# GpSimd's additions in pieces of 256 columns, and a transposition moved within the keys pass

## The edit

The four additions and multiplications of POOL in the feed-forward pass, each one instruction over 2 x 512 columns, become four instructions over 256 columns (by tile and half of the columns, Q = 256), with one semaphore increment at the end of the last. In the keys pass the job turn_x 1 (the second half of the transposed input) moves on PE from the end of a group's list to the second place of the next group's; PE's kv and proj change places, and the lists of the other engines are put in another order. The head on PE loses its last turn_x.

```diff
-PE_KEYS_END = (("keys", "proj", 0, -2), ("keys", "kv", 0, -3), ("keys", "k", 0, -1), ("keys", "kv", 1, -3),
+PE_KEYS_END = (("keys", "kv", 0, -3), ("keys", "turn_x", 1, -1), ("keys", "proj", 0, -2), ("keys", "k", 0, -1), ("keys", "kv", 1, -3),
...
-        PE_BODY = [("kv", 0, -1), ("proj", 0, 0), ("k", 0, 1), ("kv", 1, -1), ("k", 1, 1), ("kv", 2, -1), ("q", 0, 1),
-                   ("proj", 1, 0), ("turn_k", 0, 1), ("kv", 3, -1), ("q", 1, 1), ("turn_k", 1, 1), ("v", 0, 1),
-                   ("fold", 0, -1), ("turn_x", 0, 2), ("v", 1, 1), ("turn_x", 1, 2)]
-        DVE_BODY = [("top", 0, 0), ("kv", 0, -1), ("kv", 1, -1), ("stats", 0, 2), ("kv", 2, -1), ("sq", 0, 1),
-                    ("top", 1, 0), ("turn_k", 0, 1), ("pk", 0, 0), ("pk", 1, 0), ("pk", 2, 0), ("kv", 3, -1),
-                    ("turn_k", 1, 1), ("sq", 1, 1), ("pk", 3, 0), ("pk", 4, 0), ("pk", 5, 0), ("turn_x", 0, 2),
-                    ("v_out", 0, 1), ("pk", 6, 0), ("v_out", 1, 1), ("turn_x", 1, 2), ("pk", 7, 0)]
+        PE_BODY = [("kv", 0, -1), ("turn_x", 1, 1), ("kv", 1, -1), ("proj", 0, 0), ("k", 0, 1), ("k", 1, 1),
+                   ("kv", 2, -1), ("q", 0, 1), ("proj", 1, 0), ("turn_k", 0, 1), ("kv", 3, -1), ("q", 1, 1),
+                   ("turn_k", 1, 1), ("v", 0, 1), ("fold", 0, -1), ("turn_x", 0, 2), ("v", 1, 1)]
+        DVE_BODY = [("kv", 0, -1), ("top", 0, 0), ("stats", 0, 2), ("kv", 1, -1), ("kv", 2, -1), ("top", 1, 0),
+                    ("turn_k", 0, 1), ("pk", 0, 0), ("pk", 1, 0), ("kv", 3, -1), ("turn_k", 1, 1), ("pk", 2, 0),
+                    ("pk", 3, 0), ("pk", 4, 0), ("sq", 0, 1), ("sq", 1, 1), ("v_out", 0, 1), ("pk", 5, 0),
+                    ("turn_x", 0, 2), ("pk", 6, 0), ("v_out", 1, 1), ("turn_x", 1, 2), ("pk", 7, 0)]
         ACT_BODY = [("k", 0, 1), ("exp", 0, 0), ("exp", 1, 0), ("exp", 2, 0), ("exp", 3, 0), ("k", 1, 1),
-                    ("hi", 0, 0), ("hi", 1, 0), ("hi", 2, 0), ("norm", 0, 2), ("q", 0, 1), ("turn_k", 0, 1),
-                    ("hi", 3, 0), ("exp", 4, 0), ("exp", 5, 0), ("turn_k", 1, 1), ("exp", 6, 0), ("q", 1, 1),
-                    ("hi", 4, 0), ("fold", 0, -1), ("hi", 5, 0), ("hi", 6, 0), ("turn_x", 0, 2), ("v_out", 0, 1),
+                    ("hi", 0, 0), ("norm", 0, 2), ("turn_k", 0, 1), ("hi", 1, 0), ("q", 0, 1), ("hi", 2, 0),
+                    ("exp", 4, 0), ("q", 1, 1), ("turn_k", 1, 1), ("hi", 3, 0), ("hi", 4, 0), ("exp", 5, 0),
+                    ("v_out", 0, 1), ("fold", 0, -1), ("hi", 5, 0), ("exp", 6, 0), ("turn_x", 0, 2), ("hi", 6, 0),
                     ("exp", 7, 0), ("v_out", 1, 1), ("turn_x", 1, 2), ("hi", 7, 0)]
-        POOL_BODY = [("whole", 0, 1), ("z", 0, 0), ("stats", 0, 2), ("z", 1, 0), ("z", 2, 0), ("z", 3, 0),
+        POOL_BODY = [("whole", 0, 1), ("stats", 0, 2), ("z", 0, 0), ("z", 1, 0), ("z", 2, 0), ("z", 3, 0),
...
-        SP_BODY = [("x", 0, 2), ("whole", 0, 1), ("sums", 0, -1), ("q", 1, 1), ("norm", 0, 2)]
+        SP_BODY = [("x", 0, 2), ("whole", 0, 1), ("sums", 0, -1), ("norm", 0, 2), ("q", 1, 1)]
...
-            run(pe, do, PE_BODY)
+            run(pe, do, PE_BODY, HEAD[:-1])
...
-                    pool.tensor_tensor(yb[:, :, :], y[:, :, :], bias2[:, :].unsqueeze(1).broadcast_to([P, TG, D]),
-                                       ALU.add).then_inc(yb_ready, 1)
+                    for t in range(TG):
+                        for d in range(2):
+                            cols = slice(d * Q, (d + 1) * Q)
+                            last = pool.tensor_tensor(yb[:, t, cols], y[:, t, cols], bias2[:, cols], ALU.add)
+                    last.then_inc(yb_ready, 1)
```

More of the change, by code:

```diff
@@ L506, in keys_pass, with run @@
                 ("turn_x", 0, 1), ("turn_x", 1, 1)]
-        def run(eng, do, order):
+        def run(eng, do, order, head=HEAD):
             def body(g, b, i):
@@ L516, in body @@
                     do(job, n, g + lead, b + own_b if own_b else b, own_i)
-            for job, n, g in HEAD:
+            for job, n, g in head:
                 do(job, n, g, 0, g)
@@ L1682, in do @@
                     wait(pool, done, g)
-                    pool.tensor_tensor(yb[:, :, :], y[:, :, :], bias2[:, :].unsqueeze(1).broadcast_to([P, TG, D]),
-                                       ALU.add).then_inc(yb_ready, 1)
+                    for t in range(TG):
[3 more added lines that the diff above has]
+                    last.then_inc(yb_ready, 1)
                 if job == "end":
                     pool.wait_ge(base_ready, g + 1)
-                    pool.tensor_tensor(x_in[:, :, :], x_in[:, :, :], offset[:, :].unsqueeze(1).broadcast_to([P, TG, D]),
-                                       ALU.add).then_inc(offsets, 1)
+                    for t in range(TG):
+                        for d in range(2):
+                            cols = slice(d * Q, (d + 1) * Q)
+                            last = pool.tensor_tensor(x_in[:, t, cols], x_in[:, t, cols], offset[:, cols], ALU.add)
+                    last.then_inc(offsets, 1)
                     norm.invert(pool, g)
@@ L1691, in do @@
                     pool.wait_ge(normed, TG * g + TG)
-                    pool.tensor_tensor(yb[:, :, :], yb[:, :, :], gain[:, :].unsqueeze(1).broadcast_to([P, TG, D]),
-                                       ALU.mult).then_inc(gained, 1)
+                    for t in range(TG):
+                        for d in range(2):
+                            cols = slice(d * Q, (d + 1) * Q)
+                            last = pool.tensor_tensor(yb[:, t, cols], yb[:, t, cols], gain[:, cols], ALU.mult)
+                    last.then_inc(gained, 1)
                     pool.wait_ge(gained, g + 1)
                     pool.wait_ge(offsets, g + 1)
-                    pool.tensor_tensor(x_in[:, :, :], yb[:, :, :], x_in[:, :, :], ALU.add).then_inc(done, 1)
+                    for t in range(TG):
+                        for d in range(2):
+                            cols = slice(d * Q, (d + 1) * Q)
+                            last = pool.tensor_tensor(x_in[:, t, cols], yb[:, t, cols], x_in[:, t, cols], ALU.add)
+                    last.then_inc(done, 1)
             def rest():
```

## The computation

```python
xn = layernorm(x)
# Performer attention, in batches of 4 x 2048 rows of xn's shape
pq, pk = phi(q * scale), phi(k * scale)      # phi = exp(u @ omega - |u|^2/2 - max) / sqrt(M) + 1e-6
kv, z  = sum_s pk^T v, sum_s pk
h      = (pq kv / pq z) @ wo
y      = layernorm(xn + h) * ln1_g + ln1_b
h2     = gelu(y @ w1 + b1) @ w2 + b2
attn   = layernorm(y + h2) * ln2_g + ln2_b
# gated block on the row and the row before it
r      = sigmoid(mix_r(xn) @ W_r)
ffn    = r * (relu(mix_k(xn) @ W_k)^2 @ W_v)
out    = x + attn + ffn
```

## Where the time went without the edit

| What | us |
| --- | --- |
| time, median of 3 (3558.0 to 3565.6) | 3559.73 |
| profiled execution, its own time | 3562.16 |
| its span | 3560.4 |
| PE busy in the span | 3455.1 (97%) |
| DVE, ACT, POOL busy | 2618.3, 1960.4, 1415.5 |
| keys, 100 to 450 us: PE, DVE, ACT, POOL busy of 350 | 344.13, 265.92, 259.95, 177.82 |
| keys, 200 to 1000 us: PE waits for ACT keys_kv_out (L709) | 11.2, 24 times, longest 0.5 |
| feed-forward, 2200 to 2800 us: PE, DVE, POOL busy of 600 | 589.09, 442.55, 144.97 |
| feed-forward, 2800 to 3500 us: PE, DVE, POOL busy of 700 | 686.12, 514.97, 178.29 |
| POOL L1683, L1687, L1692, L1696 (1024 columns), 29 each in 2200 to 3500 us, mean | 2.46, 2.39, 2.41, 2.74 |

### Its profile

The page is one execution under the profiler, slowest core; times in us unless marked ns, Lnnn a source line. Parts: engine busy times, 40 slices in busy tenths (PEclk is TensorE's granted clock), DMA queues, the critical chain, the costliest instruction groups (busy, mean ns, idle before and its releaser), DMA issues.

```text
span 3560.4 us, 77429 instructions
## 1 busy us (share of the span) xinstructions
PE 3455.1 (97%) x29993; PEld 3154.0 (89%) x29993; DVE 2618.3 (74%) x4718; ACT 1960.4 (55%) x4239; POOL 1415.5 (40%) x983
## 2 busy tenths in 40 slices
PE   7999999999899999999999999999999999999998
PEld 6888888888788888888888889999999999999998
DVE  5877777777767778777777776777777777777777
ACT  5777777777556666666666654333334333333333
POOL 3555454544435454545454533222222222222222
PEclk9999999999899999999999999999999999999999
DMA  3222222222223323232333255344434444444443
GB/s 108 90 81 72 75 76 92 75 79 69 93 94 101 114 89 121 83 124 92 112 101 110 91 164 190 139 143 143 143 139 143 143 143 142 143 143 143 143 142 119
DMA packets 195356, 409.84 MB, mean 115 GB/s; under 512 B 27440, under 2 KB 52528, under 8 KB 194992
## 3 DMA queue, kind: packets, MB, share of 16 engines
q1 hardware_dynamic: 194992, 404.89, 33.5%
HBM read 292.50 MB, written 112.33 MB: 114 GB/s over the span
## 4 chain that ended last, share of the span: by engine, by line
PE 45%; DVE 16%; issue 4%; ACT 4%; POOL 2%; DMA 2%; SPq 0%; DVEq 0%; POOLq 0%; ACTq 0%
PE attend_gated L175 19%; PE ffn_hidden L175 11%; PE attend_num L175 6%; DVE ffn_yb L1852 4%; PE ffn_result L175 3%; PE attend_feat L1416 3%; DVE ffn_ht_lo L1822 2%; ACT ffn_ht_hi L1771 2%; DVE ffn_hs L1808 2%; DVE ffn_hs L1811 2%; PE attend_feat L1436 1%; DMA ffn_r_in<-r_d 1%; DVE ffn_ht_lo L1813 1%; DVE ffn_hs L1809 1%; PE attend_turn L1406 1%
## 5 line engine op out<-in xcount | busy, mean ns | idle before, releaser
L175 PE MATMUL ffn_hidden<-ffn_yT_hi,ffn_wa_hi 128*128 128x256 f32 x2048 | 574.5, 281 | 3.7 <-DVE ffn_wa_lo L1789 2.0
L175 PE MATMUL ffn_hidden<-ffn_yT_lo,ffn_wa_hi 128*128 128x256 f32 x2048 | 572.8, 280 | 0.0
L175 PE MATMUL ffn_hidden<-ffn_yT_hi,ffn_wa_lo 128*128 128x256 f32 x2048 | 571.6, 279 | 0.0
L1771 ACT ACTIVATE ffn_ht_hi<-ffn_hs 128x512 fp32r<-128x512 f32 x248 | 156.2, 630 | 620.2 <-DVE ffn_hs L1818 620.2
L175 PEld LDWEIGHTS ffn_hidden<-ffn_yT_hi,ffn_wa_hi 128*128 128x128 f32 x2048 | 385.1, 188 | 4.3 <-DVE ffn_wa_lo L1789 2.2
L627 POOL TENSOR_TENSOR keys_z_sum<-keys_z_sum,keys_e 128x512 f32<-128x512 f32 x192 | 266.7, 1410 | 306.1 <-ACT keys_e L695 306.1
L1822 DVE TENSOR_TENSOR ffn_ht_lo<-ffn_hs,ffn_ht_hi 128x512 fp32r<-128x512 f32 x248 | 227.0, 915 | 218.5 <-ACT ffn_ht_hi L1771 218.5
L175 PEld LDWEIGHTS ffn_hidden<-ffn_yT_hi,ffn_wa_lo 128*128 128x128 f32 x2048 | 385.1, 188 | 0.0
L175 PEld LDWEIGHTS ffn_hidden<-ffn_yT_lo,ffn_wa_hi 128*128 128x128 f32 x2048 | 384.9, 188 | 0.2
L311 POOL TENSOR_TENSOR ffn_n_rstd<-ffn_n_base,ffn_n_power 128x2 f32<-128x2 f32 x32 | 27.7, 866 | 721.2 <-DVE ffn_n_negmean L306 721.2
L695 ACT ACTIVATE keys_e<-keys_feat,keys_below 128x128 f32<-128x128 f32 x1024 | 281.7, 421 | 23.8 <-DVE keys_below L769 23.7
(11 more groups left out here) (292 smaller groups left out, 12030.2 us busy)
## 6 DMA issues: line engine op xcount, KB each, us to landing
ffn_tq<-part_d SPq DMA_DIRECT2D x248, 512.0 KB, 3.8
keys_xin<-in_L_attn_x_dram SPq DMA_DIRECT2D x32, 512.0 KB, 5.2
xn_d<-keys_xn SPq DMA_DIRECT2D x32, 512.0 KB, 4.1
xT_d<-keys_xT_whole SPq DMA_DIRECT2D x32, 512.0 KB, 2.6
u_d<-keys_uq SPq DMA_DIRECT2D x32, 512.0 KB, 2.8
shared_xTf<-xT_d SPq DMA_DIRECT2D x32, 512.0 KB, 5.8
shared_uq<-u_d SPq DMA_DIRECT2D x32, 512.0 KB, 4.8
r_d<-shared_gate SPq DMA_DIRECT2D x32, 512.0 KB, 3.1
```

The costliest lines, as they stand in the source:

```text
L175: last = pe.matmul(out, stationary[a], moving[b], start=start and n == 0, stop=stop and n == len(TERMS) - 1)
L1771: act.activation(ht[n % 2].hi[:, 3:7, :], hs[:, :, :], ACT.Copy).then_inc(s_hi, 1)
```

## Measured

Run time went up by 2.6%.

The changed kernel takes 3653.69 us (median of 4, 3650.54 to 3656.88), the kernel before in the same comparison 3562.66 us (3558.0 to 3566.46). The ratio is 1.0256, interval 1.0238 to 1.0274: 91 us slower, where 22 us faster was forecast.

What follows compares the result with a forecast made beforehand. The prediction took TensorE as the limit in the feed-forward pass. It took 22 us off there and zero for the keys pass: 3560 - 22 = 3538 us, range 3528 to 3551.

Steps and rivals of the forecast that it cites:

- That TensorE is the limit and waits for DVE's low parts: Feed-forward pass: TensorE busy for all but some 25 us from 2200 to 3500 us, waiting 24.3 us for DVE's low parts.
- That these waits stem from GpSimd holding up DVE: Feed-forward pass: DVE operations on the same SBUF side cannot end during a 1024-column GpSimd operation; low part 2.49, not 0.69 us.
- GpSimd works longer, but it has room, 21% to 25% busy there: Feed-forward pass: GpSimd's longer work in pieces fits its free time; no cost was put in the sum.
- The size of a piece: Feed-forward pass: each quarter of a GpSimd operation estimated at 0.6 to 0.75 us, from 2.41 us for 1024 columns.
- A delay falls from about 2 us to at most 0.75 us: Feed-forward pass: DVE gets through at the end of a GpSimd piece; 22 of TensorE's 26 us of waits counted as removed.
- That the keys pass stays at zero: Keys pass: the new order changes no amount of work and the fold's copy still stands; zero, give or take a few us.
- The way to a slower time that was named: Keys pass: second projection waits over 1 us for the exponentials in each of 30 groups, costing 32 us: 3570 us; slower 0.05.

## Review

### Why the prediction was wrong

**The main cause.** GpSimd's pieces made its row of three operations in the feed-forward pass (gain, sum, bias2) 2.8 us longer: 10.64 us in place of 7.84 us. SyncE issues the load of r_in only behind that row, so DVE's addition of x_in and r_in, which stands in DVE's list ahead of the next step's sums, started 2.8 us later, counted from the start of the row, and waited 6.4 us a group in place of 2.1 us (the other 1.5 us because DVE came to it sooner). TensorE then waited for those sums, 2.8 us a group in place of 0.84 us, and the group ended later, which starts GpSimd's next row later: a loop. These waits are 2.0 of the 3.0 us that a group lost; the other 1.0 us goes with stretches at half of TensorE's clock behind them (last section). In 31 groups 3.0 us make 92 us. With the addition moved one step later in DVE's list, and all pieces kept, the kernel took 3541.5 us instead of 3653.69 us; with only the offset operation, which is not in that row, cut in pieces, it took 3548.94 us; and the kernel before, without any piece but with the addition one step earlier, took 3767.82 us.

**That TensorE is the limit and waits for DVE's low parts** held: 24.3 us in 29 groups before. **That these waits stem from GpSimd holding up DVE** held for most of them: in the 27 whole groups, 18.9 of 22.5 us come right behind the row of three. One reading under it was off: the low part of 2.49 us did not end with gain but 0.56 us behind it (2628.06 and 2627.50 us). What was not asked about is DVE's wait for r_in, already 62.1 us in the same 29 groups. With that wait nearly taken away (3.6 us) and GpSimd's operations whole, the kernel took 3539.6 us, some 12 us less than with the new order of the keys pass alone (3551.18 us).

**"GpSimd works longer, but it has room, 21% to 25% busy there"** is the step that failed. (The profile's rows give 24% and 25%.) The busy share tells of free time between two rows of operations, not of the distance from the end of a row to what waits for it. There was no such distance: in the kernel before, the chain of 14.8 us from gain to DVE's addition already ended with DVE waiting 1.88 us. So the 2.8 us by which the row grew, put at nothing in the sum, went into every group. The size of a piece was off as well: pieces of 256 columns took 0.83 to 0.96 us on average by operation, single ones from 0.72 to 1.20 us, where 0.6 to 0.75 us was estimated. Whether the rest is the cost of starting a piece or a turn of DVE's was not tried apart.

**"A delay falls from about 2 us to at most 0.75 us", 22 of 26 us removed,** came true where it was counted, and was worth nothing. TensorE's waits behind the row of three, 0.44 and 0.26 us, are gone from every group of the changed kernel, 0.70 us a group or 22 us in 31 groups, and DVE's five operations of the first step there took 3.31 us in place of 5.54 us. But DVE only came 1.5 us sooner to its wait for r_in. Beside the offset operation there was no gain to begin with: DVE's five operations took 3.52 us beside four pieces, 3.58 us beside one whole operation, and 1.36 us when GpSimd rests (2646.14 to 2647.50 us in the kernel before). The Trainium skill, SBUF — State Buffer, section "Who interferes with whom", states that a DVE instruction with two SBUF inputs contends with a GpSimd instruction that reads SBUF, and that the one that comes second waits until the other ends. The trace agrees: 0.28 us became 2.49 us beside a whole operation and 0.81 to 0.84 us beside pieces. With DVE's addition moved later, the kernel took 3541.5 us with the pieces and 3539.6 us without: what they take from TensorE's waits behind the row, 0.7 us a group, comes back behind the addition, which starts 2.1 us later in the kernel with the longer row. That the one brings the other is read from the traces and was not tried alone.

**That the keys pass stays at zero** was off to the good side. The new keys order alone took 3551.18 us against 3558.6 us. The attend pass starts at 934.7 us in place of 949.7 us; 7 us of it are there by the first fold (161.1 and 168.1 us), the rest comes at about 0.3 us a group. TensorE's waits for the copy of the fold stayed, 12.1 us from 100 to 900 us in both kernels. Part of the gain shows at the start of the fold. Timeline of PE, the last product of v and the first of the fold, in the kernel before:

```profile
308.25 0.39 PE L175 MATMUL keys_ring<-keys_wv_hi,keys_xT_lo 128*128 128x512 f32 x1
308.70 0.49 PE L919 MATMUL keys_turn<-keys_fold,keys_kv_sum 128*128 128x128 f32 x2
```

and in the changed kernel:

```profile
300.02 0.40 PE L175 MATMUL keys_ring<-keys_wv_hi,keys_xT_lo 128*128 128x512 f32 x1
300.25 0.39 PE L919 MATMUL keys_turn<-keys_fold,keys_kv_sum 128*128 128x128 f32 x2
```

The fold starts 0.45 us behind the product before, and 0.23 us after. The records of waits, from which the zero was read, do not show so short a stop, because the matmuls overlap in the profile (0.39 us long, 0.23 us from start to start). Which wait of the fold ended earlier, and what gave the first 7 us, stays open.

**The way to a slower time that was named**, the second projection of the keys pass waiting for the exponentials, 3570 us, did not occur: from 170 to 900 us no wait of TensorE for them stands in the changed kernel. The slower time came from the pass that was to gain.

### What to carry to other kernels

Before an engine off the critical path is made slower, follow the end of its work to what waits for it, through SyncE and the loads; a low busy share is no slack if another engine in order already waits there. Cutting an operation that blocks another engine's chain spreads the delay over the chain: here two long delays in a row became shorter in sum, one long delay did not, and neither is worth anything if the chain then waits for something that the cutting made later. A load's consumer that may wait goes behind the next piece of work the limiting engine needs, not ahead of it.

### What was not expected of the hardware

TensorE's granted clock fell after most of the longer waits. In the changed kernel TensorE stood from 2660.1 to 2662.57 us, 2.47 us, and the windows of 0.5 us from 2661.5 us on read (PE, PEld, DVE, ACT, POOL busy, each with the instructions that touch the window, then PEclk, DMA share, GB/s):

```profile
2661.50:2662.00 0.50, 0.00 (x0) 0.00 (x0) 0.50 (x2) 0.00 (x0) 0.50 (x1) 1.00 0.54 221
2662.00:2662.50 0.50, 0.00 (x0) 0.00 (x0) 0.50 (x2) 0.00 (x0) 0.50 (x2) 1.00 0.13 49
2662.50:2663.00 0.50, 0.43 (x2) 0.44 (x3) 0.50 (x2) 0.00 (x0) 0.50 (x1) 0.53 0.00 0
...
2665.00:2665.50 0.50, 0.50 (x3) 0.50 (x3) 0.50 (x4) 0.19 (x1) 0.00 (x0) 0.50 0.00 0
2665.50:2666.00 0.50, 0.50 (x4) 0.50 (x4) 0.50 (x2) 0.00 (x0) 0.00 (x0) 0.55 0.00 0
2666.00:2666.50 0.50, 0.50 (x6) 0.50 (x6) 0.14 (x1) 0.33 (x1) 0.00 (x0) 1.00 0.00 0
```

For about 3.4 us TensorE ran at half its clock, 1.2 of 2.4 GHz, with 3 to 5 matmuls in a window of half a microsecond where there are 6 or so at the full clock. In the kernel before, the 0.44 us that it waited up to 2633.59 us was followed by 1.00 throughout. The clock does not fall after each wait: in the group ahead of this one the longest wait was 2.07 us, and the clock stayed at 1.00. The two groups, for the same 370 matmuls:

```profile
2593.50:2640.56 47.06, 44.04 (x370) 43.43 (x370) 31.40 (x64) 17.68 (x37) 14.78 (x18) 1.00 0.39 135
2640.56:2688.13 47.57, 45.10 (x370) 44.77 (x369) 31.39 (x64) 17.68 (x37) 14.60 (x19) 0.96 0.39 133
```

PE is busy 1.06 us longer in the second, so the wait of 2.47 us there cost more than its own length. The granted clock of the stretch from 2200 to 3500 us is 0.96 in the changed kernel and 0.94 in the kernel before with DVE's addition one step earlier, against 1.00 in the kernel before.
